# The perceptron of a chunk beside the recurrence of the chunk two further, and one clear for an attention's semaphores

## What was changed

Two things change. The recurrence and the perceptron of a batch get one common order on each engine: the first two chunks go as before, then the inner layer of chunk 0 follows the gather of chunk 2, and that of chunk 1 the gather of chunk 3; those of chunks 2 and 3 come behind. For that, the hidden layer lies in the keys' tile `k6`, and `z_relu` in a free part of `work`. The rows of ones in `k6`, which the hidden layer overwrites, are written again by GpSimd at the start of each attention (they were written once). And the 64 clears at an attention's end become one clear of a range, for which the semaphores are created in another order.

```diff
-        hid = region(3, 2 * R).rearrange("p (a h t) -> p a h t", a=2, h=HT)
-        z_relu = ksb
+        hid = k6[:, :].bitcast(F32).rearrange("p (a h t) -> p a h t", a=2, h=HT)
+        z_relu = work[:, 1 * R + 3 * TPC * D:2 * R].rearrange("p (a t) -> p a t", a=2)
...
+        per_attention = range(xt_ps.num, mrow_in.num + 1)
...
                 gp.memset(v_all[:, :, :, HD:VE], 1.0).then_inc(v_ones, 1)
+                for pair in range(2):
+                    row = rest_rows(pair * LOW).stop - SHIFT
+                    gp.wait_ge(v_ones, ONES * s + 1 + pair)
+                    waited(gp)
+                    gp.memset(by_half[row:row + SHIFT, :, 1, :], 1.0).then_inc(v_ones, 1)
...
-                for done in (qk_ready, exp_done, pv_done, o_copied, max_ready, max_free, m_step, mrow_ready, mrow_in,
-                             ops_loaded, q_more_in, rest_in, xt_ps, xt_sb, q_ps, q_sq, q_ss, q_rn,
-                             q_done, qt_ps, k_ps, v_ps, v_copied):
-                    pe.sem_clear(done)
-                for x in "kq":
-                    for done in part_act[x] + part_dve[x] + left[x]:
-                        pe.sem_clear(done)
-                    for kt in range(KIN):
-                        for done in lead_stored[x][kt] + rest_stored[x][kt]:
-                            pe.sem_clear(done)
-                for done in k_in + q_in + q_late:
-                    pe.sem_clear(done)
+                pe.sem_clear(per_attention)
```

```diff
                 def mix(c):
                     pe.wait_ge(rw_ready, b * KIN * C + KIN * (c + 1))
...
+                    if c == 0:
+                        pe.wait_ge(nt_sb, b * KIN * C + KIN * 3)
+                    if c == 1:
+                        pe.wait_ge(x2_ready, b * 2 * C + 2)
+                    if c >= 2:
+                        pe.wait_ge(mt_sb, b * KIN * C + KIN * (c - 1))
...
+                def gather(c):
...
+                    if c == 3:
+                        pe.wait_ge(fc_read, b * HT * C + HT)
...
+                def up(c):
+                    pe.wait_ge(mt_sb, b * KIN * C + KIN * (c + 1))
+                    for m in range(HT):
+                        n = HT * c + m
+                        if c < 2 and m < 2:
+                            pe.wait_ge(k_copied, b * KIN * C + KIN * (c + 2) + m + 1)
+                        elif c < 2 and m < 4:
+                            pe.wait_ge(kv_read, b * KIN * C + KIN * (c + 2) + m - 1)
+                        else:
+                            pe.wait_ge(fc_read, b * HT * C + n - 3)
+                        columns(c, m, wfc, n1_t, 2 + m % 4).then_inc(fc_ps, 1)
...
+                first_turn(0)
+                gather(0)
+                first_turn(1)
+                gather(1)
+                first_turn(2)
+                mix(0)
+                mix(1)
+                gather(2)
+                first_turn(3)
+                second_turn(0)
+                up(0)
+                mix(2)
+                gather(3)
+                second_turn(1)
+                up(1)
+                down(0)
+                mix(3)
+                second_turn(2)
+                up(2)
+                second_turn(3)
+                down(1)
+                up(3)
+                down(2)
+                down(3)
```

VectorE (`state` is the scan of a chunk's half, `weigh` its receptance, `late` the layer norm for the next attention):

```diff
+                seam(0)
+                gates(1)
+                seam(1)
+                for c in range(2):
+                    for kt in range(KIN):
+                        state(c, kt)
+                    for kt in range(KIN):
+                        weigh(c, kt)
+                    if c >= 1:
+                        add_mix(c - 1)
+                    seam(c + 2)
+                add_mix(1)
+                second_norm(0)
+                for c in range(2, C):
+                    for kt in range(KIN):
+                        state(c, kt)
+                    hidden(c - 2, 0, 2)
+                    weigh(c, 0)
+                    hidden(c - 2, 2, 5)
+                    weigh(c, 1)
+                    hidden(c - 2, 5, HT)
+                    second_norm(c - 1)
+                    add_mix(c)
+                second_norm(3)
+                add_out(0)
+                hidden(2, 0, 4)
+                late(0)
+                hidden(2, 4, HT)
+                add_out(1)
+                hidden(3, 0, 4)
+                late(1)
+                hidden(3, 4, HT)
+                add_out(2)
+                add_out(3)
+                late(2)
+                late(3)
```

ScalarE, from the third chunk on (`gather` copies the keys and takes the receptance's exponential, `invert` its reciprocal by Ln and Exp, `transposed` copies a turned chunk, `hidden` is the Relu and the square):

```diff
+                gather(2)
+                transposed(b * C + 3, nt_ps, nt_sb, n1_t, 3)
+                invert(2)
+                transposed(b * C, mt_ps, mt_sb, n1_t, 0)
+                squares(1)
+                hidden(0)
+                square(HT - 1)
+                rms_guess(1, ms2_ready, rms2_ready)
+                gather(3)
+                invert(3)
+                transposed(b * C + 1, mt_ps, mt_sb, n1_t, 1)
+                squares(2)
+                hidden(1)
+                square(2 * HT - 1)
+                rms_guess(2, ms2_ready, rms2_ready)
+                squares(3)
+                rms_guess(3, ms2_ready, rms2_ready)
+                transposed(b * C + 2, mt_ps, mt_sb, n1_t, 2)
+                hidden(2)
+                transposed(b * C + 3, mt_ps, mt_sb, n1_t, 3)
+                hidden(3)
```

More of the change, by code:

```diff
@@ L246, in build @@
         left = {x: [sem(f"{x}_left{i}") for i in range(2)] for x in "kq"}
-        ms_ready, ms2_ready = sem("ms_ready"), sem("ms2_ready")
         q_sq, q_rn, q_done = sem("q_sq"), sem("q_rn"), sem("q_done")
@@ L252, in build @@
         qk_ready, exp_done = sem("qk_ready"), sem("exp_done")
-        v_ones, pv_done, o_copied, attn_done = (sem(n) for n in ("v_ones", "pv_done", "o_copied", "attn_done"))
+        pv_done, o_copied = sem("pv_done"), sem("o_copied")
         max_ready, max_free, m_step = sem("max_ready"), sem("max_free"), sem("m_step")
         mrow_ready, mrow_in = sem("mrow_ready"), sem("mrow_in")
+        per_attention = range(xt_ps.num, mrow_in.num + 1)
+        v_ones, attn_done = sem("v_ones"), sem("attn_done")
+        ms_ready, ms2_ready = sem("ms_ready"), sem("ms2_ready")
         on_ps, hn_ready, ht_ps, ht_sb, y_ps, y_read = (
@@ L271, in build @@
         NCONST = 24
+        ONES = 3
         STEPS = (NT + 4 * LEAD) // 2
@@ L490, in _ @@
             by_half = k6[:, :].rearrange("p (g a t) -> p g a t", g=2, a=2)
[L491 to L494, removed]
             gp.memset(ones[:, :], 1.0).then_inc(pool_setup, 1)
@@ L736, in _, with invert @@
                            .then_inc(r_exp, 1)
-                    if c + 1 < C:
-                        transposed(b * C + c + 1, nt_ps, nt_sb, n1_t, c + 1)
+                def invert(c):
                     for kt in range(KIN):
@@ L749, in _ @@
                                        bias=ln_shift[:, :]).then_inc(r_guess, 1)
[L750 to L760, removed]
                 def square(n):
@@ L769, in square, with hidden @@
                        .then_inc(hid_ready, 1)
-                for c in range(C):
+                def hidden(c):
                     for j in range(HT):
@@ L777, in _ @@
                         act.activation(z_relu[:, j % 2, :], ps[:, 2 + j % 4, :], ACT.Relu).then_inc(fc_relu, 1)
-                        if n >= 1:
+                        if n >= 1 and (j >= 1 or c == 3):
                             square(n - 1)
@@ L781, in _ @@
                             ln_guess(b, c - 2, b * 2 + 1)
-                    if c + 1 < C:
-                        transposed(b * C + c + 1, mt_ps, mt_sb, n1_t, c + 1)
+                seam_guess(0)
+                gates_exp(b * 2, 1)
+                transposed(b * C, nt_ps, nt_sb, n1_t, 0)
+                seam_guess(1)
+                gather(0)
+                transposed(b * C + 1, nt_ps, nt_sb, n1_t, 1)
+                invert(0)
+                seam_guess(2)
+                gather(1)
+                transposed(b * C + 2, nt_ps, nt_sb, n1_t, 2)
+                invert(1)
+                squares(0)
+                seam_guess(3)
+                rms_guess(0, ms2_ready, rms2_ready)
+                gather(2)
[19 more added lines that the diff above has]
+                hidden(3)
                 square(HT * C - 1)
@@ L1041, in second_norm @@
                     rms(b, c, x1, n1, b * C + c + 1, rms2_ready, n2_ready)
-                seam(0)
-                gates(1)
-                seam(1)
                 def add_mix(c):
@@ L1052, in add_mix @@
                           .then_inc(x2_ready, 1)
-                for c in range(C):
-                    span = slice(c * CH, (c + 1) * CH)
-                    kv = [rw[:, kt, span] for kt in range(KIN)]
-                    for kt in range(KIN):
[L1058 to L1085, removed]
-                    if c >= 1:
[L1087 to L1091, removed]
@@ L1092, in recurrence, with state @@
-                add_mix(C - 1)
-                second_norm(C - 2)
-                second_norm(C - 1)
```

(102 more changed lines are left out.)

## What the kernel has to compute

```python
x = x + 0.5 * ffn(layernorm(x))      # x: 4 x 2048 x 256, float32; "ffn" is an attention of 16 heads
x = x + attn(layernorm(x))           # "attn" is a recurrence and a perceptron
x = x + 0.5 * ffn(layernorm(x))      # the same weights as the first

def attn(x):
    n = rms(x)
    k, v, r = n @ Wk.T, n @ Wv.T, sigmoid(n @ Wr.T)
    state = 0                                        # for each t along the sequence:
    wkv_t = state + eu * (k_t * v_t);  state = ew * state + k_t * v_t
    x = x + mixer_scale * ((r * wkv) @ Wo.T)
    h = leaky_relu(rms(x) @ Wfc.T, 0.5)              # 256 -> 1024
    return x + mlp_scale * ((h * h) @ Wmlp.T)        # 1024 -> 256

def ffn(x):
    q, k, v = heads(x @ Wq.T + bq), heads(x @ Wk.T + bk), heads(x @ Wv.T + bv)
    q = (q / |q| + query_embedding) * softplus(temperature)
    h = softmax(q k^T / 4) v
    return (h * gates(h)) @ Wp.T + bp                # gates: top 3 of 15 routed heads, and a shared one
```

## Baseline

| | |
|---|---|
| runs of before | 7269.24, 7279.22, 7280.02 us |
| the profiled execution's own time | 7268.23 us |
| its span in the profile | 7266.1 us |
| granted clock of TensorE, mean | 0.978 |
| TensorE busy | 6828.5 us (94%) |
| VectorE busy | 6156.9 us (85%) |
| ScalarE busy | 4747.3 us (65%) |
| GpSimd busy | 154.8 us (2%) |
| recurrence and perceptron of the first batch | about 831 to 1049 us of the span |

### One profiled run, no edit

The page is one execution under the profiler, slowest core; times in us unless marked ns, Lnnn a source line. Parts: engine busy times, 40 slices in busy tenths (PEclk is TensorE's granted clock), DMA queues, the critical chain, the costliest instruction groups (busy, mean ns, idle before and its releaser), DMA issues.

```text
span 7266.1 us, 121720 instructions
## 1 busy us (share of the span) xinstructions
PE 6828.5 (94%) x47564; PEld 2420.8 (33%) x47616; DVE 6156.9 (85%) x11796; ACT 4747.3 (65%) x5895; POOL 154.8 (2%) x57
## 2 busy tenths in 40 slices
PE   6999899999899989999989997999999999799998
PEld 3222353222422235322242224522233222462222
DVE  7999549996899954999689995599968999559996
ACT  3777536777477753677747774367764777437776
POOL 0000000000000000000000000000000000000000
PEclk9999999999999999999999998999999999899999
DMA  5000012000400001100040000110004000021100
GB/s 156 19 19 1 1 38 68 19 19 10 131 19 19 1 1 55 51 19 19 13 128 19 19 1 1 61 45 19 19 13 128 19 19 1 1 67 39 36 1 24
DMA packets 186385, 242.90 MB, mean 33 GB/s; under 512 B 15552, under 2 KB 164032, under 8 KB 185792
## 3 DMA queue, kind: packets, MB, share of 16 engines
q1 hardware_dynamic: 185792, 234.91, 11.7%
HBM read 124.75 MB, written 109.05 MB: 32 GB/s over the span
## 4 chain that ended last, share of the span: by engine, by line
DVE 73%; PE 19%; ACT 4%; issue 3%; SPq 0%; DMA 0%; DVEq 0%; another core or an unknown queue 0%; ACTq 0%
DVE pmax L928 66%; PE ps L1215 3%; PE ps L1543 3%; ACT work L633 2%; PE ps L1356 2%; PE ps L1240 2%; PE ps L1389 1%; PE ps L1255 1%; PE ps L1378 1%; PE ps L1482 1%; PE ps L1463 1%; PE ps L1297 1%; DVE st_words L1068 1%; DVE x_res L993 1%; DVE mrow L920 1%
## 5 line engine op out<-in xcount | busy, mean ns | idle before, releaser
L928 DVE TENSOR_REDUCE pmax<-ps 128x1 f32<-128x512 f32 x8192 | 5102.4, 684 | 97.1 <-PE ps L1378 53.2
L633 ACT ACTIVATE work<-ps 128x1024 f32<-128x1024 f32 x4096 | 3996.0, 1021 | 1139.7 <-PE ps L1356 1127.8
L1356 PE MATMUL ps<-work,k 64*128 64x512 bf16 (+1 forms) x16384 | 3196.7, 380 | 7.2 <-ACT work L633 1.3
L1378 PE MATMUL ps<-k,work 64*128 64x512 bf16 x8192 | 2783.5, 384 | 77.2 <-DVE pmax L928 76.2
L1389 PE MATMUL ps<-work 128*32 128x512 f32 x16384 | 2183.1, 605 | 4.8 <-ACT work L633 4.8
L1356 PEld LDWEIGHTS ps<-work,k 64*128 64x128 bf16 (+1 forms) x16384 | 964.0, 94 | 2094.7 <-ACT work L633 1585.2
L1378 PEld LDWEIGHTS ps<-k,work 64*128 64x128 bf16 x8192 | 746.9, 93 | 1304.4 <-DVE pmax L928 1030.0
L1389 PEld LDWEIGHTS ps<-work 128*32 128x32 f32 x16384 | 322.5, 108 | 510.2 <-issue 494.7
L948 DVE RECIPROCAL rden<-ps 128x16 f32<-128x16 f32 x128 | 32.5, 254 | 482.0 <-PE ps L1463 479.0
L1215 PE MATMUL ps<-work,wfc 128*128 128x512 f32 x512 | 223.2, 594 | 10.1 <-ACT work L540 10.1
L1543 PE MATMUL ps<-wmlp,work 128*128 128x256 f32 x1024 | 223.0, 379 | 0.0
(11 more groups left out here) (147 smaller groups left out, 3429.5 us busy)
## 6 DMA issues: line engine op xcount, KB each, us to landing
q_lead<-work SPq DMA_DIRECT2D x128, 256.0 KB, 2.8
k<-k_lead SPq DMA_DIRECT2D x48, 512.0 KB, 6.5
work<-q_lead SPq DMA_DIRECT2D x48, 512.0 KB, 11.6
k_lead<-work SPq DMA_DIRECT2D x64, 256.0 KB, 2.8
q_rest<-work SPq DMA_DIRECT2D x64, 256.0 KB, 2.7
k_lead<-stage_words SPq DMA_DIRECT2D x64, 256.0 KB, 3.3
k<-k_rest SPq DMA_DIRECT2D x48, 256.0 KB, 7.8
work<-q_rest SPq DMA_DIRECT2D x48, 256.0 KB, 12.7
```

The source lines that it names most:

```text
L633: act.activation(prob[:, g % 2, 2 * half:2 * half + 2, :], ps[:, E_BANK + 2 * half:E_BANK + 2 * half + 2, :], ACT.Exp)\
L928: ve.tensor_reduce(pmax[:, at:at + 1], ps[:, bank, :], AX.X, ALU.max).then_inc(max_free, 1)
L1356: return pe.matmul(ps[:, E_BANK + 2 * (h % LOW) + h // LOW, :], k6[rows, at_k:at_k + P], q6[rows, at_q:at_q + CH], start=not rest, stop=bo ...
L1378: pe.matmul(ps[:, bank, :], q6[lead_rows(h), at_q:at_q + P], k6[lead_rows(h), at_k:at_k + CH], start=True, stop=True).then_inc(max_ready, 1)
```

## Expected

Most of the kernel is the scores' loops, left alone; DVE bounds the recurrence's first part, TensorE the perceptron. Sum: 7279 - 56 (clears) - 12 (clock) + 8 (order) = 7219 us, range 7185 to 7248; faster 0.93, same 0.04, slower 0.03.

## Timing with the edit

The edit saved 0.53% of the run time.

The changed kernel takes 7239.27 us (median of four runs, 7229.94 to 7240.02), against 7279.62 us before: 40 us less, a ratio of 0.9947 (95% interval 0.9931 to 0.9963).

The account below looks back on a forecast made before the run.

Parts of the forecast that it names:

- The clear: At the end of all eight attentions: one instruction of some 0.2 us replaces 64 clears of 7.21 us, saving 56 us.
- 12 us more by the clock: In the turning after each attention: about 1.5 us more saved each if TensorE's clock holds, 12 us.
- The new order: In recurrence and perceptron: TensorE's gaps are moved, not filled; 2 us lost in each of four passes, 8 us.
- The ones written again: Rows of ones renewed in the keys' tile: they cost GpSimd time that nobody waits for; no term in the sum.
- The strongest way to a slower end: The range clear costs as much as its single clears and the order loses 8 us a pass: 7310 us; slower 0.03.

## Looking back

### Why the prediction was right in sign and range, and 20 us too low

The kernel was forecast to gain 60 us (7219 us, range 7185 to 7248) and gained 40 (7279.6 to 7239.3 us). The main cause of the gain is the one clear. With the clear alone the kernel took 7207.7 us, 71 us less than before; the rest of the change costs 31.5 us of that. The two terms that missed, the order and the ones, missed in the same direction, and together they used up most of the 29 us between the forecast and the upper end of its range.

**The clear, forecast at 56 us and 12 us more by the clock.** Right, in size too. From the last score to the first turning transpose each of the eight attentions went from 10.9 to 3.9 us, 8 x 7.0 = 56 us. The one clear leaves TensorE 0.13 us behind the last copy, where 0.2 us had been an estimate. The clock is not lost in the short wait that is left: the turning stage took 20.0 us for 21.5 in the first attention and about 26.2 for 26.8 in the second, 8 us in all, where 12 were forecast. About 7 of the 71 us are left; most of that lies in the attentions' beginnings, which vary by as much between executions of the kernel before, and no run ties it to the clear.

**The new order, forecast to lose 2 us in each pass, 8 us, because the gaps of TensorE are moved and not filled.** The mechanism was right and the size was off. The inner layers of chunks 0 and 1 did wait for copies queued on ScalarE behind the inversion, and the second mix did wait for VectorE. The stretch of recurrence and perceptron takes 6.0 us more a pass (224.3 for 218.3 us), so 24 us, three times the forecast. The term that was mis-sized is the slow clock behind the waits: of the 6.0 us, 4.3 are slower matmuls and 1.7 more idle time. The waits for the copies were 3.23 and 4.48 us, and the inner layers behind them took 17.01 and 15.69 us, not 13.8, 5.1 us more together. The granted clock of the stretch was 0.92 for 0.94. The forecast had named the slow matmuls behind such waits and then charged too little for them. The cause is shown: with ScalarE copying each of those two turned chunks ahead of the inversion, two pairs of lines exchanged, the waits were 0.80 and 0.86 us, both inner layers took 14.00 us, and the kernel took 7205.5 us, 34 us less than the changed kernel. The rival reading, that the second mix's place ahead of the gather does the harm, does not explain the loss: the mix waited there too, 2.21 us, and the stretch took 213.5 to 215.2 us, less than the 218.3 of the old order. What the mix's wait costs was not tried alone. So the new order itself is worth something once the copies are not late: that kernel is 12.7 us faster than the one with the old order, the one clear and the ones rewritten (7218.2 us). It is not clearly faster than the one clear alone (7207.7 us): what the order gains, the ones take.

**The ones written again, forecast to cost nothing because nobody waits for GpSimd.** This step failed. Each attention now has GpSimd write rows of ones that were written once before. With the clear and the rewriting, and order and tiles of before, the kernel took 7218.2 us, 10.5 us more than with the clear alone. No row shows an engine waiting for the ones, but VectorE is held up while it writes: a 128 x 64 TENSOR_SCALAR of 0.20 us took 2.31 us and ended 0.05 us after the memset. TensorE waits 1.95 us for what follows, and four matmuls at the lower clock take 2.77 us for 1.88. Over the five places of that kernel VectorE loses 6.9 us; how much of the 10.5 us is this and how much is the clock was not separated. The trace of before held the warning: at the program's start, while the same ones were written, a TENSOR_SCALAR of 0.17 us took 6.07 us. The Trainium skill, in SBUF — State Buffer, section SBUF: two separate sides, says that VectorE in a two-port mode and GpSimd share a port pair as an exclusive lock, and that whichever comes first holds it for the whole instruction. This case's trace agrees: the two ends lie 0.05 us apart, and the TENSOR_TENSOR right before, with the memset running, took its usual 0.22 us. That TENSOR_SCALAR here runs in such a mode is only inferred.

**The sum.** 71 us gained by the clear, 10.5 us lost by the ones and 21 us by order and tiles (7218.2 to 7239.3 us) make the 40 us. The terms do not add up strictly: with the single clears kept, the rest of the change cost 18 us, 7297.1 against 7279 us, and not 31.5. Of this difference of 13 us about 9 lie in the recurrence with the perceptron, which took 222.1 us a pass there and 224.3 with the one clear. The waits ahead of the two inner layers were alike, 2.88 and 4.48 us for 3.23 and 4.48, and the layers took the same. The first two mixes took 5.44 and 3.69 us there and 6.45 and 5.38 with the one clear, which is TensorE's clock and not a longer wait: ahead of the fast second mix stood 3.10 us, ahead of the slow one 2.08. Why the clock was low in the one and not in the other stays open. The two traces of before, 11 us apart, differ in the same way, by matmuls at the lower clock. Whether the hidden layer costs something of its own in the keys' tile was not tried alone; the products of the outer layer took 13.81 us in either tile.

**The strongest way to a slower end** was a clear of a range as dear as its parts. It did not come.

### What to carry to other kernels

Put a run of bookkeeping instructions on the critical engine into one where the language allows it, and look for it under "issue" in the chain: 64 clears were 7.2 us each time. When an engine's list is reordered, check on every other engine what stands in front of the one copy that the new order waits for: two exchanged pairs of lines were worth 34 us here. Look as well at what an engine off the critical path holds up while it works: a small write that nobody waits for cost 10.5 us here. And count what a wait costs TensorE twice, as the wait and as the slow matmuls behind it.

### What the runs showed of the hardware

- With one clear of a range of 64 semaphores TensorE's first transpose starts 0.13 us behind the last copy's end, so the clear takes no more than that; 64 single clears take 7.21 us, 0.11 us each.
- A GpSimd memset of only 2 partitions by 8192 bf16 takes 6.92 us, and a VectorE TENSOR_SCALAR from and to SBUF that starts meanwhile ends with it: 2.31 us for 0.20 us, and in the changed kernel 0.78 to 3.42 us at its five places. TENSOR_TENSOR, TENSOR_REDUCE and casts out of PSUM that started meanwhile were not held up.
- Behind a wait of 1.3 us TensorE kept its full clock (granted clock 1.00 from 800.7 to 824.6 us of the changed kernel). Behind 3.23 and 4.48 us it ran at 1.2 GHz, half of its 2.4, for part of the inner layers, 17.01 and 15.69 us for 13.73. Behind 1.95 us four matmuls took 2.77 us for 1.88, and behind 2.08 us a mix took 5.38 us, while behind 3.10 us the same mix took 3.69. The length of the wait alone does not tell.
- Two executions of one kernel differ by 11 us, 7266.1 and 7277.2 us, nearly all of it in how the attentions begin. The Trainium skill, in TensorE: Matmul & The Clock Gate, section Part 1: The HAM clock gate, says that the gate's phase at a kernel's start makes the number of slow matmuls vary from run to run. The two traces agree with that; no run here shows that phase itself.
